# Attention and mixture of experts on eight cores: loads, query features, routing and output banks reordered

## What was changed

The load of the key weights goes ahead of that of the other 512 tokens, and their product with `center` ahead of those tokens' transposes. The first half of the queries, with its exponential and features, goes ahead of the last pair of `key_input_sum`, of the copy of `knT` and of `ksum_heads`. `norm2(3)` moves from ScalarE to VectorE. VectorE's `lo0(0)` goes into the middle of the routing steps and `lo0(1)` ahead of the copy of `combineT`. The transpose of the routing weights now stands behind the first chunk of expert 3, and the first six outputs swap their two banks, with the waits that belong to them.

```diff
--- before.py
+++ after.py
@@ -159,7 +159,7 @@
         LAST = E - 1
         OUTPUTS = [(e, slice(0, HW)) for e in range(E - 1)]
         OUTPUTS += [(E - 1, slice(h * HW // 2, (h + 1) * HW // 2)) for h in range(2)]
-        y_ps = [bank[b] for b in (4, 7, 4, 7, 4, 7, 6, 3, 1)]
+        y_ps = [bank[b] for b in (7, 4, 7, 4, 7, 4, 6, 3, 1)]
 
         NAMES = """x_own_in x_other_in wk_in w_attn_in small_in w1_in w2_in
             unit_set one_set filled consts_set center_set ident_set masks_once masks_set
@@ -215,8 +215,8 @@
                     .then_inc(s[landed], 16)
 
             tokens(0, "x_own_in")
+            sp.dma_start(wk_sb[:, :], wkT).then_inc(s["wk_in"], 16)
             tokens(1, "x_other_in")
-            sp.dma_start(wk_sb[:, :], wkT).then_inc(s["wk_in"], 16)
             sp.dma_start(w_attn_sb[:, :], w_attn).then_inc(s["w_attn_in"], 16)
             sp.dma_start(smalls_sb[:, :], smalls).then_inc(s["small_in"], 16)
             sp.dma_start(w1_sb[:, :], w1T).then_inc(s["w1_in"], 16)
@@ -372,9 +372,9 @@
                 act.wait_ge(s["q_ps_done"], h + 1)
                 A.activation(exp_q[:, cols(2 * h, 2)], q_ps[h], ACT.Exp, bias=minus_one[:, :]).then_inc(s["exp_q_done"], 1)
 
+            exp_queries(0)
             act.wait_ge(s["knT_ps_done"], TILES)
             A.activation(knT[:, :], knT_ps, ACT.Copy).then_inc(s["knT_done"], 1)
-            exp_queries(0)
             exp_queries(1)
 
             def copy(dst, src):
@@ -411,8 +411,6 @@
             act.wait_ge(s["xn2T_done"], 1)
             A.activation(xn2_hi[:, cols(0, 2)], xn2T_ps[0], ACT.Copy).then_inc(s["xn2_hi_done"], 1)
             scales2(1)
-            act.wait_ge(s["rstd2_done"], 2)
-            norm2(3)
             A.preload_act_table_set(GELU_TABLES)
 
             def gelu(i, c):
@@ -500,10 +498,10 @@
                 t = cols(2 * h, 2)
                 V.scalar_tensor_tensor(qfT[:, t], exp_q[:, t], 1.0, q_ps[h], ALU.min, ALU.max).then_inc(s["qf_done"], 1)
 
+            query_features(0)
             dve.wait_ge(s["ksum_done"], 1)
             dve.wait_ge(s["masks_set"], 1)
             V.tensor_tensor(ksum_heads[:, :], ksum_ps, head_mask[:, :], ALU.mult).then_inc(s["ksum_heads_done"], 1)
-            query_features(0)
             query_features(1)
             dve.wait_ge(s["kvT_ps_done"], 1)
             V.tensor_tensor(kvT_heads[:, :], kvT_ps, head_mask[:, :], ALU.mult).then_inc(s["kvT_done"], 1)
@@ -549,12 +547,18 @@
             normed_lo(0)
             dve.wait_ge(s["rstd2_done"], 2)
             norm2(2)
+            norm2(3)
             router_logits(2)
-            dve.wait_ge(s["xn2_act"], 2)
             router_logits(3).then_inc(s["logits_done"], 1)
             dve.wait_ge(s["xn2T_done"], 2)
             V.tensor_copy(xn2_hi[:, cols(2, 2)], xn2T_ps[1]).then_inc(s["xn2_hi_done"], 1)
             normed_lo(1)
+
+            def lo0(h):
+                dve.wait_ge(s["gelu_done"], h + 1)
+                t = cols(2 * h, 2)
+                V.tensor_tensor(hidden_lo[:, 0, :, t], bank[1 + h][:, :].rearrange("p (c n) -> p c n", c=FC),
+                                hidden_hi[:, 0, :, t].bitcast(F32), ALU.subtract).then_inc(s["lo_dve"], 1)
 
             routed = [0]
 
@@ -584,6 +588,7 @@
             ranked = step(V.tensor_tensor(order[:, :, :], at_least, rank[:, :, :], ALU.mult))
             after(both_gaps)
             V.tensor_tensor(gaps[:, :, :], gap1, gap2[:, :, :], ALU.add).then_inc(s["gaps_done"], 1)
+            lo0(0)
             after(aboves)
             after(ranked)
             in_order = step(V.scalar_tensor_tensor(ordered[:, :, :], above, 2.0 * E, order[:, :, :], ALU.mult, ALU.add))
@@ -604,12 +609,6 @@
                 h = h_ps[LAST % 3][c][:, :]
                 V.tensor_tensor(h, h, combine_all[:, LAST, :], ALU.mult).then_inc(s["hidden_weighed"], 1)
 
-            def lo0(h):
-                dve.wait_ge(s["gelu_done"], h + 1)
-                t = cols(2 * h, 2)
-                V.tensor_tensor(hidden_lo[:, 0, :, t], bank[1 + h][:, :].rearrange("p (c n) -> p c n", c=FC),
-                                hidden_hi[:, 0, :, t].bitcast(F32), ALU.subtract).then_inc(s["lo_dve"], 1)
-
             def lo(i, c):
                 if i == LAST:
                     dve.wait_ge(s["hi_done"], i * FC + c + 1)
@@ -639,12 +638,11 @@
                 V.tensor_tensor(acc[:, t], y_ps[n][:, t], acc[:, t], ALU.add)\
                     .then_inc(s[("halves_first", "halves_second")[h]], 1)
 
+            lo0(1)
             dve.wait_ge(s["combT_ps_done"], 1)
             V.tensor_scalar(combineT[:, :], combT_ps, 0.5, None, ALU.mult).then_inc(s["combT_done"], 1)
-            lo0(0)
             dve.wait_ge(s["x1T_done"], 2)
             V.tensor_tensor(acc[:, :], x1T_ps[:, :], x_boT[:, :], ALU.add).then_inc(s["added"], 1)
-            lo0(1)
             lo(1, 0)
             lo(1, 1)
             lo(2, 0)
@@ -696,13 +694,13 @@
 
             token_columns(0)
             token_columns(1)
-            pe.wait_ge(s["x_other_in"], 16)
-            token_columns(2)
-            token_columns(3)
             pe.wait_ge(s["wk_in"], 16)
             pe.wait_ge(s["center_set"], 1)
             pe.wait_ge(s["xT_done"], 2)
             T.matmul(wkc_ps, center, wk_sb[:, 0:D], start=True, stop=True).then_inc(s["wkc_ps_done"], 1)
+            pe.wait_ge(s["x_other_in"], 16)
+            token_columns(2)
+            token_columns(3)
 
             def spread_scales(n):
                 for j in range(2 * n, 2 * n + 2):
@@ -737,19 +735,19 @@
             keys(2)
             keys(3)
             key_input_sum(0)
-            key_input_sum(1)
             pe.wait_ge(s["w_attn_in"], 16)
             T.matmul(wqvc_ps, center, w_attn_sb[:, 0:2 * D], start=True, stop=True).then_inc(s["wqvc_ps_done"], 1)
             pe.wait_ge(s["small_in"], 16)
             T.matmul(cr_ps, center, smalls_sb[:, ROUTER:ROUTER + E], start=True, stop=True).then_inc(s["cr_ps_done"], 1)
-            key_input_sum(2)
-            key_input_sum(3)
 
             def queries(h):
                 T.matmul(q_ps[h], wqc, xsT[:, cols(2 * h, 2)], start=False, stop=True).then_inc(s["q_ps_done"], 1)
 
+            key_input_sum(1)
+            key_input_sum(2)
             pe.wait_ge(s["wqvc_done"], 1)
             queries(0)
+            key_input_sum(3)
 
             def residual(j):
                 T.matmul(x1_ps[j], x_boT[:, cols(j)], center_router[:, :], start=True, stop=False)
@@ -793,8 +791,8 @@
             attention(1)
 
             def normed_columns(h):
-                pe.wait_ge(s["xn2_dve"], h + 1)
-                pe.wait_ge(s["xn2_act"], h + 1)
+                pe.wait_ge(s["xn2_dve"], 1 + 2 * h)
+                pe.wait_ge(s["xn2_act"], 1)
                 for j in pairs[h]:
                     last = T.transpose(xn2T_ps[h][:, cols(j % 2)], xn2[:, j, :], ident[:, :])
                 last.then_inc(s["xn2T_done"], 1)
@@ -822,14 +820,17 @@
                     last = from_rest(i, c, t)
                     if t.stop == HW:
                         last.then_inc(s["h_done"], 1)
+                    if (i, c) == (3, 0):
+                        pe.wait_ge(s["combine_done"], 1)
+                        T.transpose(combT_ps, combine[:, :, :].rearrange("p e j -> p (e j)"), ident[:, :]).then_inc(s["combT_ps_done"], 1)
 
             def output_products(n):
                 i, t = OUTPUTS[n]
                 dst = y_ps[n][:, t]
                 if n == 0:
+                    pe.wait_ge(s["combT_done"], 1)
+                if n == 1:
                     pe.wait_ge(s["added"], 1)
-                if n == 1:
-                    pe.wait_ge(s["combT_done"], 1)
                 if 2 <= n < 6:
                     pe.wait_ge(s["weighed"], n - 1)
                 if i % EXPERTS_PER_PART == 0:
@@ -869,8 +870,6 @@
             last.then_inc(s["h_done"], 1)
             hidden_products(1, half[1])
             hidden_products(2, half[1])
-            pe.wait_ge(s["combine_done"], 1)
-            T.transpose(combT_ps, combine[:, :, :].rearrange("p e j -> p (e j)"), ident[:, :]).then_inc(s["combT_ps_done"], 1)
             for i in range(3, E):
                 if i % EXPERTS_PER_PART == 0:
                     pe.wait_ge(s["w1_lo_done"], i // EXPERTS_PER_PART + 1)
```

## The computation

```python
xn = layernorm(x)
q, k, v = heads(xn @ wq.T), heads(xn @ wk.T), heads(xn @ wv.T)
qf, kf = elu(q) + 1, elu(k) + 1
denom = sum(qf * sum(kf, tokens), dims) + 1e-6
x = x + join((qf @ (kf.T @ v)) / denom) @ wo.T + bo
h = layernorm(x)
top, idx = top_k(h @ router_w.T, 2)
combine = scatter(softmax(top), idx)                  # tokens x 8
y[e] = gelu(h @ w1[e].T + b1[e]) @ w2[e].T + b2[e]    # exact gelu
return x + sum_e combine[:, e] * y[e]
```

## Where the time went without the edit

| | us |
|---|---|
| median of 3 runs (lowest, highest) | 50.48 (50.24, 50.93) |
| the profiled execution's own time | 50.95 |
| its span on the cores | 48.1 to 49.2 |
| span of the core that the page shows | 49.1 |
| busy there: PE, PEld, DVE, ACT, POOL | 42.0, 34.8, 32.0, 32.2, 34.6 |
| its key weights, from issue to landing | 3.8 |
| the same on core 0 | 5.4 |

### Profiler output for the unedited kernel

How to read it: one execution, slowest core, us unless ns; L and a number is a source line. 1 busy time by engine, 2 the same in 40 slices (tenths; PEclk the granted TensorE clock), 3 DMA queues, 4 the chain that set the end, 5 groups by cost and what they waited for, 6 DMA issues and landing times.

```text
span 49.1 us, 796 instructions; the slowest of 8 cores (48.1 to 49.2 us)
## 1 busy us (share of the span) xinstructions
PE 42.0 (86%) x235; PEld 34.8 (71%) x235; DVE 32.0 (65%) x109; ACT 32.2 (65%) x71; POOL 34.6 (70%) x47
## 2 busy tenths in 40 slices
PE   1999989999999978999928999999999999968000
PEld 1899749999788943999814887887788778847000
DVE  2305984970056668769689750923799999996910
ACT  3600777563637885999999999999999944500000
POOL 1820069999999999999999509199999487487000
PEclk9999999999999999999999999999999999999999
DMA  0099898999500000000000025238996000000033
GB/s 0 22 278 284 131 192 227 293 360 380 247 7 13 0 0 0 0 0 7 0 0 13 8 87 158 102 122 295 292 375 243 25 13 0 0 0 0 7 112 102
DMA packets 2501, 5.40 MB, mean 110 GB/s; under 512 B 288, under 2 KB 960, under 8 KB 2240
## 3 DMA queue, kind: packets, MB, share of 16 engines
q1 hardware_dynamic: 2496, 5.34, 34.6%
HBM read 5.06 MB, written 0.28 MB: 109 GB/s over the span
## 4 chain that ended last, share of the span: by engine, by line
ACT 40%; PE 34%; DVE 9%; issue 4%; POOLq 3%; POOL 3%; DVEq 1%
ACT hidden_hi L421 15%; ACT bank L423 9%; PE bank L680 5%; ACT hidden L423 5%; PE bank L715 4%; PE bank L722 4%; ACT hidden_hi L430 3%; PE bank L694 3%; ACT bank L431 3%; POOLq L51 3%; POOL acc L319 3%; DVE bank L605 3%; PE bank L683 3%; ACT bank L445 2%; PE bank L758 2%
## 5 line engine op out<-in xcount | busy, mean ns | idle before, releaser
L289 POOL TENSOR_TENSOR w_lo<-w_sb,w_hi 128x512 fp32r<-128x512 f32 x8 | 10.2, 1278 | 0.6
L421 ACT ACTIVATE hidden_hi<-bank,smalls_sb 128x512 fp32r<-128x512 f32 x12 | 9.5, 794 | 0.0
L319 POOL TENSOR_TENSOR acc<-acc,weighted_y 128x512 f32<-128x512 f32 x6 | 7.8, 1294 | 1.9 <-DVE weighted_y L625 1.0
L809 PE MATMUL bank<-xn_hi,w_hi 128*128 128x256 f32 (+1 forms) x22 | 7.8, 355 | 1.3 <-DVE hidden_lo L610 1.2
L618 DVE TENSOR_TENSOR hidden_lo<-bank,hidden_hi 128x512 fp32r<-128x512 f32 x10 | 6.7, 678 | 2.9 <-ACT bank L423 2.9
L810 PE MATMUL bank<-xn_hi,w_lo 128*128 128x256 f32 (+1 forms) x22 | 7.3, 333 | 0.0
L813 PE MATMUL bank<-xn_lo,w_hi 128*128 128x256 f32 (+1 forms) x22 | 7.1, 332 | 0.0
L313 POOL TENSOR_TENSOR hidden_lo<-hidden,hidden_hi 128x512 fp32r<-128x512 f32 x4 | 5.2, 1288 | 2.8 <-ACT hidden L423 2.8
L839 PE MATMUL bank<-hidden_hi,w_hi 128*128 128x512 f32 (+1 forms) x18 | 6.6, 372 | 0.0
L840 PE MATMUL bank<-hidden_hi,w_lo 128*128 128x512 f32 (+1 forms) x18 | 6.6, 370 | 0.0
L809 PEld LDWEIGHTS bank<-xn_hi,w_hi 128*128 128x128 f32 x22 | 4.1, 188 | 2.9 <-DVE hidden_lo L610 1.9
(11 more groups left out here) (126 smaller groups left out, 91.5 us busy)
## 6 DMA issues: line engine op xcount, KB each, us to landing
combine_all<-combine_dram SPq DMA_DIRECT2D x8, 256.0 KB, 8.4
w_sb<-w1T SPq DMA_DIRECT2D x1, 1024.0 KB, 8.7
w_sb<-w2T SPq DMA_DIRECT2D x1, 1024.0 KB, 10.7
x_sb<-x_tok SPq DMA_DIRECT2D x2, 256.0 KB, 3.5
out<-acc SPq DMA_DIRECT2D x2, 128.0 KB, 1.8
w_attn_sb<-w_attn SPq DMA_DIRECT2D x1, 192.0 KB, 4.9
smalls_sb<-smalls SPq DMA_DIRECT2D x1, 80.0 KB, 5.2
wk_sb<-wkT SPq DMA_DIRECT2D x1, 64.5 KB, 3.8
```

The source lines that it names most:

```text
L289: g.tensor_tensor(lo[:, part(n)], whole[:, part(n)], hi[:, part(n)].bitcast(F32), ALU.subtract)\
L319: g.tensor_tensor(acc[:, :], acc[:, :], weighted_y[:, e, :], ALU.add).then_inc(s["added"], 1)
L421: A.activation(hidden_hi[:, i, c, :], h, ACT.Gelu, bias=bias).then_inc(s["hi_done"], 1)
L809: T.matmul(dst, w1_hi[:, chunk(i, c)], xn2_hi[:, t], start=True, stop=False)
```

## Forecast, written ahead of the run

The prediction took the key and query stage, then ScalarE's gapless GELU stream, to set the time, with early delays going through to the end. Start +0.1, queries +0.3 and `norm2(3)` -0.1 made +0.3: 50.8 us, range 49.9 to 51.5.

## On the chip

Change in run time: +6.0%.

The changed kernel takes 53.59 us (median of 4, 53.55 to 54.38) against 50.70 us (4 runs) before: a ratio of 1.060, 95% interval 1.048 to 1.072. The forecast was 50.8 us, with 51.5 as its upper bound. The spans of the cores, 48.1 to 49.2 us before, now lie between 48.8 and 51.9 us: some cores lose almost nothing, others almost three microseconds, and the slowest one counts. Throughout, a median is taken over all executions of a kernel, and a ratio over those that the chip's slower state had not lengthened, so the two can differ by some tenths of a per cent.

A forecast was written before the change was run, and what follows sets the result against it.

The forecast's parts named there:

- The start: Key weights and first scaled tokens: earlier load wins at most about 0.5 us, later tokens and transposes cost 0.1 to 0.4; sum +0.1.
- The queries reordered: First queries ahead of the last key sum: copy of `knT` slips about 0.5 us, delaying expert 0's second half; counted +0.3.
- `norm2(3)`: Entry of the GELU stage: table load starts 0.4 us earlier, but tanh waits for the gaps; gains 0.05 to 0.1 us.
- The early `lo0(0)`: Routing steps: delays the routing weights by about 0.6 us, which their use several microseconds later should absorb.
- rival: Strongest: key weights' load bounds the slowest core in most executions, routing moves up, 49.7 us; faster by over 2% given 0.12.

## Review

### Why the prediction was wrong

The main cause of the outcome is the start of the kernel. The change loads the key weights ahead of the other 512 tokens and multiplies them ahead of those tokens' transposes. That product waits for ScalarE's copy of the first transposes, which leaves TensorE without work for 0.56 us in the middle of its first work, and the other tokens land later (median 5.7 us instead of 4.9, up to 7.4). On some cores TensorE then runs the key stage at half speed: four equal transposes took 1.06 us instead of 0.60. With the start put back, the changed kernel went from 53.59 to 51.48 us; the start alone cost 2.8% on the kernel before, the swap of the two loads alone 3.8%, and two spare matmuls in the gap brought the start's cost down from 2.8% to 1.5%.

Point by point:

- **The start, forecast at +0.1 us.** This is the step that failed. The sum weighed an earlier load, worth up to 0.5 on one core, against transposes and tokens 0.1 to 0.4 later. It took each matmul's duration from the trace of before as fixed, and the landing of the loads on one core as if it held for the slowest. The weights did land earlier, at a median of 4.4 us instead of 5.9, but none of the four kernels that load them first was faster than the kernel before. Alone on the kernel before it measured +1.55 us (52.11 against 50.56; 1.4 by the ratio of 1.028). On the changed kernel's core 5, four transposes took 1.06 us instead of 0.60, and the first scaled tokens came at 8.19 us, against 6.92 on core 6 before. The forecast read the page's core as one that had nothing to win; it should have asked what a gap there may cost.
- **The queries reordered, forecast at +0.3.** The mechanism was right: the copy of `knT` slips behind 0.43 us of matmul and an exponential, and nothing behind it gives that back. With this reordering alone, the time from the first scaled tokens to the copy was 6.10 instead of 5.67 us, 0.43 more on undisturbed cores, so the term was a little too small; the kernel's time moved by 0.4% (-0.6 to +1.4), which does not resolve it.
- **`norm2(3)`, a scaling of the second layernorm, moved to VectorE, forecast at -0.05 to -0.1.** The table load for the GELUs and the first GELUs did start 0.4 us earlier, and the tanh between the two halves of expert 0 then waited 0.35 us for the gaps, its input from VectorE. From the copy of `knT` to the second half of expert 0 it was 10.71 us before and 10.72 after. Gain: none. That the gain would be lost was foreseen, that the remainder would be zero was not.
- **The early `lo0(0)`, a subtraction put into the middle of the routing steps, forecast to delay the routing weights by 0.6 us and to be absorbed.** The size was nearly right: their store came 2.46 instead of 1.74 us behind the second half of expert 0, 0.72 later, of which 0.50 arises at the subtraction and 0.22 at the moved transpose and copy behind it. That it would be absorbed held on most cores only, and this is a second step that missed. On some cores the broadcast loads of these weights are late in either kernel (VectorE's weighing waited 1.1 us for them on core 6 before, 2.6 on core 5 after). Where the second of them lands 11.4 us or more behind the second half of expert 0, VectorE's addition of the last expert's bias takes 1.8 us instead of 0.75 and the end comes 1.0 to 2.2 us later: on 9 of 24 traced cores with the later store, on 2 of 40 without it. The wait of 1.1 us stood on the page of the kernel before, and it was the sign that this path had no slack left there. With the start put back, 0.92 us of loss stayed (51.48 against 50.56; 0.8 by the ratio of 1.015), of which 0.43 is the queries. That the other half is this tail fits the traces. The routing changes alone on the kernel before gave a ratio of 1.005 (0.999 to 1.011), which doesn't show it by itself.
- **The range.** 49.9 to 51.5 us was built from fixed durations, and no rival in it had TensorE change its speed. Slower by over 2% had been given 0.14.

The parts don't quite add up. The start alone on the kernel before cost 1.55 us, taken out of the changed kernel it gave back 2.11. With 0.92 for the rest, the parts alone make 2.5 us of the 2.9 measured, and by the ratios 4.3% of 6.0%. The slowest core sets the time, and on core 5 of the changed kernel the late start and the long tail fell together; that this makes the difference was not tested.

### What to carry to other kernels

A reorder that puts a wait into TensorE's early work may have to be priced by the rest of the stage at half speed, not by the wait: here gaps of 0.56 us, and waits of about 1.5 us where only the loads were swapped, went with stages at half speed on some cores. So look for the gaps that a new order opens, and for loads moved behind others. On eight cores, price each step for the core on which the load lands last, since a core like that can set the time. An operation pulled ahead of a long chain (here 0.7 us ahead of a store and eight broadcast loads) moves all that hangs behind it, even if the engine's total work is the same; that it costs nothing on most cores says little when more than one core in three loses a microsecond.

### What the runs showed of the hardware

- **TensorE's level doesn't follow the wait alone.** With the loads swapped, cores that waited 1.45 and 1.51 us for the same tokens fell to a granted clock of 0.50 for about three microseconds; two others that waited 1.36 and 1.39 us stayed at 1.00 (spans of 51.0 and 49.3 us). With the start put back in the changed kernel, core 5 stood idle longer than any of them, 1.68 us, and kept its speed:

```profile
6.84 0.49 PE L703 MATMUL bank<-wk_sb,center_router 128*128 128x128 f32 x2 [1.68 <-DMA wk_sb<-wkT]
```

On the core that had waited 1.51 us, the engine was at work again from 6.95, and the slower matmuls began at 8.64. The Trainium skill describes such a fall in "TensorE: Matmul & The Clock Gate", section "HAM oscillation — how this bites in real kernels", for a kernel whose matmuls wait for DMA; the trace agrees that such a wait can be followed by a fall, here to 0.50.
- **The profile's column for the granted clock reads 1.00 before the clock's first rise.** On core 5 of the changed kernel four transposes took 1.06 us at 7.44 and 0.62 at 9.68, with the column at 1.00 in both places. At the start of a kernel the duration of equal matmuls is the better clock.
- **VectorE and GpSimd hold each other up, and 0.1 to 0.2 us decide which of them pays.** VectorE's line 630, the addition of the last expert's bias, reads and writes SBUF only. Two cores of the changed kernel, first core 6, VectorE then GpSimd:

```profile
39.35 0.75 DVE L630 SCALAR_TENSOR_TENSOR weighted_y<-combine_all,smalls_sb,weighted_y 128x512 f32<-128x512 f32 x1
```

```profile
39.50 1.75 POOL L313 TENSOR_TENSOR hidden_lo<-hidden,hidden_hi 128x512 fp32r<-128x512 f32 x1
```

And core 5, VectorE then GpSimd:

```profile
39.58 1.82 DVE L630 SCALAR_TENSOR_TENSOR weighted_y<-combine_all,smalls_sb,weighted_y 128x512 f32<-128x512 f32 x1
```

```profile
39.55 1.31 POOL L313 TENSOR_TENSOR hidden_lo<-hidden,hidden_hi 128x512 fp32r<-128x512 f32 x1
```

Where VectorE came first by 0.15 us, GpSimd took 1.75 us and VectorE 0.75; where GpSimd came first by 0.03, GpSimd took 1.31 and VectorE 1.82. Over all traced cores, GpSimd began 0.12 to 0.18 us behind VectorE on 53 and took 1.74 to 1.79 us; on the 11 others it took 1.28 to 1.31 and VectorE 1.81 to 1.85. On ten of these GpSimd had begun first, by 0.02 to 0.04 us. On the eleventh, core 6 of the kernel before, VectorE had begun first by 0.02 us and paid all the same:

```profile
36.85 1.85 DVE L631 SCALAR_TENSOR_TENSOR weighted_y<-combine_all,smalls_sb,weighted_y 128x512 f32<-128x512 f32 x1
```

```profile
36.87 1.29 POOL L313 TENSOR_TENSOR hidden_lo<-hidden,hidden_hi 128x512 fp32r<-128x512 f32 x1
```

"GPSIMD Engine Reference" in the Trainium skill, section Specifications, has GpSimd's SBUF interfaces shared with VectorE, with contention for VectorE instructions that have two SBUF inputs; the trace agrees, and puts the price at 1.07 us for VectorE or 0.45 us for GpSimd.
